# The sum of two products moved from VectorE to TensorE, and read from PSUM

### What does this kernel compute?

```python
psi, phi = complex halves of x @ W_psi.T + b_psi, x @ W_phi.T + b_phi
gate = sigmoid(x @ W_gate.T + b_gate)
H = causal convolution of gate * psi with exp((-exp(log_gamma) + i * omega) * t * |dt|)
y = _proj(H.real) * phi.real + _proj(H.imag) * phi.imag      # the sum in question
x = x + _layernorm(y)
x = x + _layernorm(_L0_ffn_ref(_layernorm(x, axis=-1), ...), axis=-1)   # top 2 of 8 experts
```

### Which lines change?

For tiles 0 to 5 TensorE adds the two products by multiplying each with the identity and accumulating into `ps_gate`; `out_stats` and `o_norm` read the sum there. `phi_mm`, which overwrites the bank, waits for `o_norm` of an earlier tile. Tiles 6 and 7 keep the addition on VectorE.

```diff
--- before.py
+++ after.py
@@ -264,6 +264,8 @@
         ps_xT, ps_gate = ps[0][:, 0, :], ps[0][:, 1, :]
         ps_psi = ps[1]
         ps_h = ps[2]
+        ps_o = ps_gate.rearrange("p (t d) -> p t d", d=D)
+        SUMMED = NT - 2
         ps_rT = [ps[3][:, 0, :]] * (LISTED + 1) + [ps[2][:, 0, :]] * (NT - LISTED - 1)
         ps_route = ps[3][:, 1, :]
         ps_phi = [ps_gate, ps_psi[:, 0, :]]
@@ -517,7 +519,7 @@
                 act.wait_ge(S.c_rs2, t.n + 1)
                 wait(act, S.c_x2, t.n)
                 for k in range(TT):
-                    last = nc.scalar.activation(o_n[:, k, :], o[:, k, :], ACT.Identity,
+                    last = nc.scalar.activation(o_n[:, k, :], (o if t.n >= SUMMED else ps_o)[:, k, :], ACT.Identity,
                                                 bias=nm_c[:, k:k + 1], scale=rs_c[:, k:k + 1])
                 last.then_inc(S.c_on, 1)
 
@@ -842,13 +844,15 @@
                 dve.wait_ge(S.c_hn, t.n + 1)
                 dve.wait_ge(S.b_phi, t.n + 1)
                 vec_.tensor_tensor(h_n[:], h_n[:], phi[:, t.mod].rearrange("p t c d -> p c t d"), ALU.mult).then_inc(S.c_prod, 1)
-                dve.wait_ge(S.c_prod, t.n + 1)
-                wait(dve, S.c_on, t.n)
-                vec_.tensor_tensor(o[:], h_n[:, 0], h_n[:, 1], ALU.add).then_inc(S.c_o, 1)
+                if t.n >= SUMMED:
+                    dve.wait_ge(S.c_prod, t.n + 1)
+                    wait(dve, S.c_on, t.n)
+                    vec_.tensor_tensor(o[:], h_n[:, 0], h_n[:, 1], ALU.add).then_inc(S.c_o, 1)
 
             def out_stats(t):
                 dve.wait_ge(S.c_o, t.n + 1)
-                statistics(chained(S.ln2_step, 11, t), lambda k: o[:, k, :], moments_c, TT)
+                at = o if t.n >= SUMMED else ps_o
+                statistics(chained(S.ln2_step, 11, t), lambda k: at[:, k, :], moments_c, TT)
 
             def ln_out(t, other):
                 n = slice(0, TT)
@@ -1215,12 +1219,21 @@
                         last.then_inc(signal, 1)
 
             def phi_mm(t):
+                wait(pe, S.c_on, min(t.n - 1, SUMMED))
                 pe.wait_ge(S.a_u, t.n + 1)
                 for k in range(TT):
                     at = ps_phi[k // 2][:, (k % 2) * 2 * D:(k % 2 + 1) * 2 * D]
                     pe.matmul(at, x_c[:, t.mod, k * P:(k + 1) * P], pw[:, 3 * D:5 * D], start=True, stop=False)
                     last = pe.matmul(at, ones_r[:], pb_rows[:], start=False, stop=True)
                 last.then_inc(S.b_phi_mm, 1)
+
+            def halves_mm(t):
+
+                pe.wait_ge(S.c_prod, t.n + 1)
+                wait(pe, S.a_gate, min(t.n + 3, NT))
+                for c in range(2):
+                    last = pe.matmul(ps_gate, ident, h_n[:, c].rearrange("p t d -> p (t d)"), start=(c == 0), stop=(c == 1))
+                last.then_inc(S.c_o, 1)
 
             def h_mm(t):
                 pe.wait_ge(S.b_back, t.n + 1)
@@ -1276,6 +1289,8 @@
                     logits_mm(at(3))
                 if at(-1):
                     x_T(at(-1))
+                if at(2):
+                    halves_mm(at(2))
                 if at(1) and at(0):
                     h_mm(at(1))
                 if at(3):
```

### What does the profiler show before the change?

The page is one execution under the profiler, slowest core; times in us unless marked ns, Lnnn a source line. Parts: engine busy times, 40 slices in busy tenths (PEclk is TensorE's granted clock), DMA queues, the critical chain, the costliest instruction groups (busy, mean ns, idle before and its releaser), DMA issues.

```text
span 445.4 us, 8869 instructions
## 1 busy us (share of the span) xinstructions
PE 347.3 (78%) x1981; PEld 282.6 (63%) x1982; DVE 296.5 (67%) x1260; ACT 246.7 (55%) x669; POOL 188.5 (42%) x253
## 2 busy tenths in 40 slices
PE   0658357858777684998989699999999999992930
PEld 0336254745647383887777588888888888881410
DVE  5799999999999999968848234444444444430690
ACT  2724356565665737678655456666666666650063
POOL 0000000085848573867677844444444444442054
PEclk9898686878686866999989989999999999997875
DMA  8202112030303031213122321111111111105733
GB/s 249 94 0 71 35 39 71 1 95 25 102 25 107 13 115 46 52 42 98 56 65 68 102 62 50 48 47 46 44 46 48 46 43 48 42 24 155 241 95 95
DMA packets 29951, 30.60 MB, mean 69 GB/s; under 512 B 4336, under 2 KB 24688, under 8 KB 29920
## 3 DMA queue, kind: packets, MB, share of 16 engines
q1 hardware_dynamic: 25600, 21.33, 17.2%
q0 software_dynamic: 4320, 8.92, 5.9%
HBM read 18.23 MB, written 12.01 MB: 68 GB/s over the span
## 4 chain that ended last, share of the span: by engine, by line
PE 51%; DVE 31%; issue 7%; ACT 5%; DMA 3%; POOL 1%; POOLq 0%; SPq 0%; DVEq 0%; ACTq 0%
PE ps L1300 20%; PE ps L1317 12%; PE ps L1307 6%; DVE stats L740 3%; DVE rot L780 3%; DVE g L797 3%; PE ps L1382 3%; PE ps L1213 2%; DVE w_lo L809 2%; PE ps L1234 2%; PE ps L1235 2%; PE ps L1291 1%; DVE h_n L844 1%; ACT h_n L512 1%; DVE rot L1146 1%
## 5 line engine op out<-in xcount | busy, mean ns | idle before, releaser
L396 POOL DMA_INDIRECT lists<-rows,slot_u x64 | 82.8, 1293 | 19.3 <-issue 18.4
L428 POOL DMA_INDIRECT results<-gate,dest x71 | 69.9, 984 | 16.9 <-POOL carrier L427 11.7
L1317 PE MATMUL ps<-w_down,h_T 128*128 x568 | 75.4, 276 | 0.9 <-ACT gate L598 0.9
L1146 DVE TENSOR_TENSOR rot<-ps,u 128x512 f32<-128x512 f32 x71 | 49.0, 690 | 32.2 <-ACT u L587 31.4
L1317 PEld LDWEIGHTS ps<-w_down,h_T 128*128 128x128 f32 x568 | 69.2, 192 | 1.3 <-issue 1.3
L1300 PE MATMUL ps<-w_hi,pb_hi 128*128 x142 | 63.5, 447 | 4.1 <-DVE rot L1146 4.1
L592 ACT ACTIVATE h_T<-ps 128x512 f32<-128x512 f32 x71 | 42.5, 599 | 35.9 <-PE ps L1307 35.8
L1300 PE MATMUL ps<-w_lo,pb_hi 128*128 x142 | 57.6, 405 | 0.0
L1300 PE MATMUL ps<-w_hi,pb_rows 128*128 x142 | 57.4, 404 | 0.0
L587 ACT ACTIVATE u<-ps 128x512 f32<-128x512 f32 x71 | 42.5, 599 | 20.8 <-PE ps L1300 19.4
L1138 DVE COPY dest_weight<-x_c 128x1 int32<-128x1 int32 x71 | 10.8, 152 | 63.9 <-ACT pb_hi L582 63.9
(11 more groups left out here) (171 smaller groups left out, 711.2 us busy)
## 6 DMA issues: line engine op xcount, KB each, us to landing
x_c<-lists SPq DMA_DIRECT2D x71, 65.0 KB, 1.9
raw<-experts SPq DMA_DIRECT2D x8, 512.0 KB, 3.9
w_hi<-results SPq DMA_DIRECT2D x8, 512.0 KB, 7.6
w_down<-experts SPq DMA_DIRECT2D x8, 256.0 KB, 4.4
out<-xt SPq DMA_DIRECT2D x8, 256.0 KB, 2.3
results<-gate,dest POOLq DMA_INDIRECT x71, 2.3
lists<-rows,slot_u POOLq DMA_INDIRECT x64, 2.5
lists<-raw SPq DMA_DIRECT2D x8, 65.0 KB, 1.8
```

What stands on the lines that cost most here:

```text
L396: nc.gpsimd.indirect_dma_start(lists, bass.IndirectOffsetOnAxis(ap=slot_u[:, t.mod, j:j + 1], axis=0), rows[:, t.mod, j // TOPK, j % TOPK, ...
L428: nc.gpsimd.indirect_dma_start(results, bass.IndirectOffsetOnAxis(ap=dest[:, t.mod % 4:t.mod % 4 + 1].bitcast(U32), axis=0), y_out[:, t.mo ...
L1146: vec_.tensor_tensor(hidden[:, t.mod % 2, :], ps_gu(t, 1), silu[:, t.mod % 2, :], ALU.mult).then_inc(S.m_h, 1)
L1317: last = pe.matmul(ps_y, h_T[:, t.mod % 2, c * P:(c + 1) * P], w_down_cols[:, bass.ds(col + c * D, D)], start=(c == 0), stop=(c == IC - 1))
```

### How fast was the old version?

| | |
|---|---|
| median of 3 runs | 448.99 us (446.64 to 449.36) |
| profiled execution | 447.2 us, span 445.4 us |
| busy: TensorE, VectorE, ScalarE, GpSimd | 347.3, 296.5, 246.7, 188.5 us |
| chain of waits, by engine | TensorE 51%, VectorE 31%, issue 7%, ScalarE 5% |

### Did it help?

The edit cost 2.5% of the run time.

The kernel after the change takes 459.82 us (median of 4 runs, 458.95 to 460.74), the kernel before, run beside it, 448.59 us (446.64 to 449.36): 11.2 us more, a ratio of 1.0253 with a 95% interval of 1.0228 to 1.0277. The profiled execution took 458.95 us, its span 457.1 us.

A forecast was written before the change was run, and what follows sets the result against it. VectorE was taken to bound the touched phase. Four slots at 2.4 us plus 1.0 and 1.5 us gave about 12 us more; with the low clock weighed as likeliest, it predicted 459.5 us, range 451 to 464.

The forecast's parts named there:

- VectorE bounds these slots: In the slots of tiles 0 to 5, VectorE, busy 20.32 of 20.70 us, sets the pace; its losses or waits shift everything behind.
- TensorE's place in the order and not the products set the start of the sum: TensorE's sum waits behind logits and the next tile's transposes, ending at 118.64 us; the products are ready at 116.92.
- the two matmuls cost 3.5 us at the low clock: TensorE's sum, two matmuls of two instructions each, priced from the projection's 873 ns at about 3.5 us.
- the low clock would hold: TensorE's granted clock, 0.75 in the slot before, stays low during the sum; weighed as likeliest.
- the sum at full clock: Alternative: added columns keep TensorE at full clock; matmuls about 1.75 us, wait 1.2, net 0.7 a slot, 4 us in all.
- Its best case: Full clock and an earlier start hide the sum behind rot, saving 0.6 us in each of six slots: 445.5 us.
- the wait per slot: VectorE's statistics, ready at 119.2 us, wait for TensorE's sum until 122.3; the slot grows by about 2.5 us.
- tiles 0 and 5: Slots with no logits ahead of the sum (tile 0) or no transposes (tile 5): taken at 1.0 and 1.5 us.
- `phi_mm`'s wait for the normalisation costs nothing: On TensorE, phi_mm starts about 1 us later, but project ends some 2 us before u needs it: nothing added.
- the h products have slack: The later h products on TensorE have slack before the next root, so nothing is added.

### Why was the prediction right, and where its terms were off?

The cause of the 11.2 us is a new wait of the engine that sets the pace. VectorE saved the addition, 0.61 us a tile, and got in exchange a wait for TensorE of 1.5 to 3.0 us a tile, 14.5 us in all for the six tiles. With both engines forming the sum and VectorE's used, so that only the wait is gone, the kernel took 450.2 us, 9.6 us less than with the change. (A slot below is the stretch of the first block's pipeline that holds one tile's sum; rot is the VectorE operation of 2.3 us between the products and the statistics; `phi_mm` is TensorE's projection for phi, and u the product of gate and psi that VectorE forms from the projections behind it.)

- That VectorE bounds these slots, 20.32 of 20.70 us busy before, and passes on what it waits for: right. The slots of tiles 2 and 3 grew to 22.5 and 23.0 us, and the last tile began 10.6 us later.
- That TensorE's place in the order and not the products set the start of the sum: right. In the slot of tile 3 the products were ready at 121.85 us and the sum began at 123.37 us, behind the logits and the transposes. With the sum put ahead of the transposes, and still behind the logits, the kernel took 457.6 us, 2.2 us less, by 2.1 us less of waits.
- That the two matmuls cost 3.5 us at the low clock, read as four times the 873 ns of the projection's instructions of the same shape: right in size, and partly by luck. From the sum's start to the next matmul it was 3.41 to 3.42 us in tiles 1, 3 and 4 and 2.90 us in tile 2; the granted clock over it was 0.50 in tiles 1, 3 and 4 and 0.59 in tile 2. But 873 ns is no figure of the low clock. It is the mean of instructions at both clocks (the line below the list): in the kernel before, the six of one slot took 2.81 us at a granted clock of 1.00 and the six of another 5.05 us at 0.55. The sum's own instructions in tile 3 took 1061 ns each, and four of them only 3.42 us, since successive records overlap. The two errors nearly cancel. The sum's length is the larger part of the loss, larger than the place in the order: with the products rounded to fp32r and summed by two instructions in place of four, the sum took 1.00 us, the waits fell to 1.6 us, and the kernel to 447.6 us, 1.3 us under the time before.
- That the low clock would hold: right for most of the sum. TensorE comes to it from two gaps of about 2 us, in which it waits for ScalarE. With those filled by matmuls whose result nobody reads the granted clock of the slot was 1.00, the sum took 1.72 us, and the kernel 450.0 us. The prediction had priced the sum at full clock as well, at about 4 us over the kernel before; here it was 1.1 us over. Its best case, in which the sum hides behind rot and 0.6 us a slot is gained, did not come: the sum still starts behind the transposes, those then wait 0.46 us for ScalarE, and VectorE waited 0.63 us in the slot of tile 2. Only in tile 5, which has no transposes ahead of its sum, was there no wait.
- The term that was mis-sized: the wait per slot, 3.1 us by the forecast's times (from 119.2 to 122.3 us). It measured 2.80, 2.43, 2.98 and 2.79 us in tiles 1 to 4, so the net was 1.8 to 2.4 us a slot in place of 2.4 (its own times, 119.76 and 122.3 us, give 2.5), and 10.8 us in all in place of 12; tiles 0 and 5, taken at 1.0 and 1.5 us, gave 0.9 and 1.4. One part of the gap is that the forecast let the sum begin at the recorded end of the transposes, 1.09 us after their start, while in tile 3 it began 0.88 us after it. Another is that in tile 2, the shortest, part of the sum already ran at full clock (593 ns its shortest instruction, against 1061 in tile 3). The predicted 459.5 us lay below its own sum of 449 and 12 us by a weighing of the full clock; that it met the measured time owes something to luck.
- That `phi_mm`'s wait for the normalisation costs nothing: right. In the slot of tile 3 it began 1.68 us behind the VectorE operation that opens the slot instead of 0.60 us, but the projections behind it ended 3.35 us ahead of u, more than the 2.05 us before: they ran at full clock (2.81 us in place of 4.51 us), which the prediction had not counted on. The granted clock of the slot rose from 0.75 to 0.85.
- That the h products have slack: it holds for the roots, where VectorE shows no wait, but not at the end of the first block. There the first table of the expert tiles waits for the h products of tile 6. In the changed kernel this is hidden behind the wait for the sum; with that wait taken away it appeared, 1.17 us where both engines formed the sum and 1.83 us where TensorE summed in fp32r.

The projection's instructions behind the 873 ns, kernel before, 60 to 165 us (count; shortest, median and longest in ns):

```profile
L1213 PE MATMUL ps<-x_c,pw x30: 592/969/1193, 66.5 to 153.1; 128*128 128x512 f32 x30
```

What is not settled: the last 0.4 us (11.2 less 10.8), or 1.1 us by the two profiled executions (11.7 us longer, the last tile 10.6 us later); the runs of each kernel spread by 1 to 3 us. With the fp32r sum the first table of the expert tiles starts 0.3 us earlier than before, so about 1 us of that kernel's 1.3 us is not accounted for either. Nor was the sum tried ahead of the logits, or with only one of the two gaps filled.

TensorE: Matmul & The Clock Gate (Trainium skill, Part 1, "Wait — 56ns, not 53.3ns?") gives 426.7 and 215.7 ns from start to start of matmuls of 512 columns at 1.2 and 2.4 GHz, and FP8 and Floating Point Precision (Trainium skill, "TensorE Precision Notes") four passes for fp32. An estimate from both pages, 2 x 4 passes, gives 3.41 us at the low clock and 1.73 us at the full one; the traces agree, with 3.42 us and 1.72 us.

### What carries over to other kernels?

Work taken off the engine that sets the pace is a gain only if its result is back by the time that engine needs it; find what the other engine has queued ahead of it, and price the work at the clock granted in that stretch. Here 0.6 us of addition was replaced by a TensorE sum of 3.4 us with only a 2.3 us operation to hide it, and it began 1.5 us late. A shorter form of the moved work, two instructions in place of four at the price of rounding the products to fp32r, was worth more than a place ahead of the transposes.

### What did the runs show of the hardware?

- The same four matmul instructions (fp32, 128x512) took 3.42 us at a granted clock of 0.50, where TensorE came from two gaps of about 2 us, and 1.72 us at 1.00, where those gaps were filled with matmuls whose result nobody reads: the ratio of the two clock levels, 1.2 and 2.4 GHz. Adding work to TensorE made the kernel 9.8 us faster than without it.
- Two fp32r matmuls of 512 columns took 1.00 us until the next matmul at a granted clock of 0.50, where half of the fp32 sum's 3.42 us had been expected.
- The mean of an instruction group can mix both clocks: the projection's instructions before the change averaged 873 ns and lay between 592 and 1193 ns.
- VectorE's statistics of 128x128 tiles take about as long from PSUM as from SBUF (284 and 279 ns), and ScalarE's normalisation is only a little faster from PSUM (457 and 483 ns).
